# Stablemax cross-attention: one head's 1/(1+r) moved to GpSimd, three heads' max(x,0) to ScalarE

## The edit

- The query projection is scaled by -0.25 instead of 0.25, so that the banks hold -x.
- VectorE makes 1+r of heads 0 and 1, then, once ScalarE has read banks 2 and 3, 1+r of heads 2 and 3, then max(x,0) of head 0.
- ScalarE makes max(x,0) of heads 2 and 3 as soon as the scores are there, that of head 1 once VectorE has made its first instruction, then, once VectorE has made its second, Ln and Exp of heads 0 to 2.
- GpSimd raises head 3 of `low` to the power -1 in place, element by element against a tile of -1, between its other jobs, whose order is laid out by quads.

```diff
+            nc.gpsimd.memset(minus[:], -1.0).then_inc(minus_set, 1)
+            def power(n):
+                pool.wait_ge(neg_ready, 2 * (n + 1))
+                nc.gpsimd.tensor_tensor(low[n % RING][:, 3], low[n % RING][:, 3], minus[:], ALU.pow).then_inc(power_ready, 1)
...
+            for b in range(-3, B):
+                for quad in range(QUADS4):
+                    if known(b):
+                        power(QUADS4 * b + quad)
+                    if quad == 1 and known(b + 3):
+                        normalise(b + 3)
+                    if quad == 2 and known(b + 1):
+                        spread(b + 1)
+                    if quad == 2 and known(b + 2):
+                        add_bias(b + 2)
...
             def elementwise(n):
-                act.wait_ge(neg_ready, n + 1)
+                act.wait_ge(sc_raw, n + 1)
                 if n >= RING:
                     act.wait_ge(pv_raw, n - RING + 1)
-                nc.scalar.activation(flat(high[n % RING][:, 2:4]), t["psum"][:, 2:4, :].rearrange("p r s -> p (r s)"), ACT.Relu).then_inc(upper_ready, 1)
-                nc.scalar.activation(flat(low[n % RING][:]), flat(low[n % RING][:]), ACT.Ln, bias=1.0).then_inc(ln_ready, 1)
+                nc.scalar.activation(flat(high[n % RING][:, 2:4]), t["psum"][:, 2:4, :].rearrange("p r s -> p (r s)"), ACT.Relu, scale=-1.0).then_inc(upper_ready, 1)
+                act.wait_ge(neg_ready, 2 * n + 1)
+                nc.scalar.activation(flat(high[n % RING][:, 1:2]), bank[1][:], ACT.Relu, scale=-1.0).then_inc(middle_ready, 1)
+                act.wait_ge(neg_ready, 2 * (n + 1))
+                nc.scalar.activation(flat(low[n % RING][:, 0:3]), flat(low[n % RING][:, 0:3]), ACT.Ln).then_inc(ln_ready, 1)
                 act.wait_ge(ln_ready, n + 1)
-                nc.scalar.activation(flat(low[n % RING][:]), flat(low[n % RING][:]), ACT.Exp, scale=-1.0).then_inc(low_ready, 1)
+                nc.scalar.activation(flat(low[n % RING][:, 0:3]), flat(low[n % RING][:, 0:3]), ACT.Exp, scale=-1.0).then_inc(low_ready, 1)
...
-                nc.vector.tensor_scalar(flat(low[n % RING][:]), HEADS4.rearrange("p r s -> p (r s)"), -1.0, 0.0, ALU.mult, ALU.max).then_inc(neg_ready, 1)
-                nc.vector.tensor_scalar(flat(high[n % RING][:, 0:2]), HEADS4[:, 0:2, :].rearrange("p r s -> p (r s)"), 0.0, None, ALU.max).then_inc(high_ready, 1)
+                nc.vector.tensor_scalar(flat(low[n % RING][:, 0:2]), HEADS4[:, 0:2, :].rearrange("p r s -> p (r s)"), 0.0, 1.0, ALU.max, ALU.add).then_inc(neg_ready, 1)
+                dve.wait_ge(upper_ready, n + 1)
+                nc.vector.tensor_scalar(flat(low[n % RING][:, 2:4]), HEADS4[:, 2:4, :].rearrange("p r s -> p (r s)"), 0.0, 1.0, ALU.max, ALU.add).then_inc(neg_ready, 1)
+                nc.vector.tensor_scalar(flat(high[n % RING][:, 0:1]), bank[0][:], -1.0, 0.0, ALU.mult, ALU.max).then_inc(high_ready, 1)
```

More of the change, by code:

```diff
@@ L1657, in layer1_stablemax @@
         u = [sb(f"u{k}", [P, QUADS4, S]) for k in SIDES]
-        rec = sb("rec", [P, TB, XH])
+        rec, minus = sb("rec", [P, TB, XH]), sb("minus", [P, TB, S])
         cn, oT = sb("cn", [P, TB, D]), sb("oT", [P, DC, S])
-        names = ("w_in", "consts", "bo_raw", "bo_set", "z", "zT_raw", "zT", "q_raw", "q", "sc_raw", "neg", "high", "upper", "blank", "ones", "v",
+        names = ("w_in", "consts", "bo_raw", "bo_set", "z", "zT_raw", "zT", "q_raw", "q", "sc_raw", "neg", "high", "upper", "middle", "power", "minus", "blank", "ones", "v",
                  "ln", "low", "pv_raw", "u", "uT_raw", "rec", "cn", "T_raw", "oT", "o_raw", "bo_added", "x_done")
-        (w_in, consts, bo_raw, bo_set, z_ready, zT_raw, zT_ready, q_raw, q_ready, sc_raw, neg_ready, high_ready, upper_ready, blank, ones, v_ready,
+        (w_in, consts, bo_raw, bo_set, z_ready, zT_raw, zT_ready, q_raw, q_ready, sc_raw, neg_ready, high_ready, upper_ready, middle_ready, power_ready, minus_set, blank, ones, v_ready,
          ln_ready, low_ready, pv_raw, u_ready, uT_raw, rec_ready, cn_ready, T_raw, oT_ready, o_raw, bo_added, x_done) = (sem(n) for n in names)
@@ L1699, in _ @@
                 nc.gpsimd.memset(vx[k][:, :, :, XD:XD + 1], 1.0).then_inc(ones, 1)
[L1700 to L1707, removed]
-                if b > 1:
[L1709 to L1717, removed]
+            nc.gpsimd.memset(minus[:], -1.0).then_inc(minus_set, 1)
@@ new lines, in power, with normalise @@
+            def power(n):
+                pool.wait_ge(neg_ready, 2 * (n + 1))
+                nc.gpsimd.tensor_tensor(low[n % RING][:, 3], low[n % RING][:, 3], minus[:], ALU.pow).then_inc(power_ready, 1)
+            def normalise(b):
+                if b > 1:
+                    pool.wait_ge(zT_raw, b - 1)
+                for c in range(TB):
+                    n = b * TB + c
+                    nc.gpsimd.tensor_scalar(z[b % 2][:, c, :], t["X"][:, n, :], t["mean"][:, n:n + 1], t["rstd"][:, n:n + 1],
+                                            ALU.subtract, ALU.mult).then_inc(z_ready, 1)
@@ new lines, in spread, with add_bias @@
+            def spread(b):
+                pool.wait_ge(v_in[b % 2], 16 * (b // 2 + 1))
+                if b > 1:
+                    pool.wait_ge(pv_raw, QUADS4 * (b - 1))
+                nc.gpsimd.tensor_copy(vx[b % 2][:, :, :, 0:XD], v[b % 2][:].rearrange("p n (h e) -> p n h e", h=XH)).then_inc(v_ready, 1)
+            def add_bias(b):
+                x = t["X"][:, b * TB:(b + 1) * TB, :]
+                pool.wait_ge(z_ready, (b + 1) * TB)
+                pool.wait_ge(bo_set, 1)
+                nc.gpsimd.tensor_tensor(x, x, bo[:, None, :].to_broadcast([P, TB, D]), ALU.add).then_inc(bo_added, 1)
@@ L1719, in _ @@
+            pool.wait_ge(minus_set, 1)
+            for b in range(-3, B):
[8 more added lines that the diff above has]
+                        add_bias(b + 2)
         @block.scalar
@@ L1743, in scores @@
                     pe.wait_ge(high_ready, n)
-                    pe.wait_ge(upper_ready, n)
+                    pe.wait_ge(middle_ready, n)
                 for c2 in range(TB):
@@ L1771, in weighted @@
                 pe.wait_ge(high_ready, n + 1)
-                pe.wait_ge(upper_ready, n + 1)
+                pe.wait_ge(middle_ready, n + 1)
+                pe.wait_ge(power_ready, n + 1)
                 if quad == 0:
@@ L1871, in queries @@
                 dve.wait_ge(q_raw, b + 1)
-                nc.vector.scalar_tensor_tensor(qT[b % 2][:], halves(Q), 0.25, bq4[:, :, None].to_broadcast([P, DC, S]), ALU.mult, ALU.add).then_inc(q_ready, 1)
+                nc.vector.scalar_tensor_tensor(qT[b % 2][:], halves(Q), -0.25, bq4[:, :, None].to_broadcast([P, DC, S]), ALU.mult, ALU.add).then_inc(q_ready, 1)
             def weighted(b, quad):
@@ L1903, in _ @@
             ch.did(nc.vector.tensor_copy(bvb[:], cols[:, 2, :, None].to_broadcast([P, DC, P])))
-            ch.did(nc.vector.tensor_scalar(bq4[:], cols[:, 0, :], 0.25, None, ALU.mult))
+            ch.did(nc.vector.tensor_scalar(bq4[:], cols[:, 0, :], -0.25, None, ALU.mult))
             ch.see()
```

## What the kernel has to compute

```python
def stablemax(x):
    s = jnp.where(x >= 0, x + 1.0, 1.0 / (1.0 - x))
    return s / jnp.sum(s, axis=-1, keepdims=True)

scores = jnp.einsum('bhqd,bhkd->bhqk', q, k) / np.sqrt(HD)
attn = stablemax(scores)
context = jnp.einsum('bhqk,bhkd->bhqd', attn, v)
```

## Where the time went without the edit

| what | value |
|---|---|
| time, median of 3 | 3254.55 us |
| profiled execution: its time, its span | 3256.03 us, 3254.3 us |
| busy, share of the span: TensorE, VectorE, ScalarE, GpSimd | 85%, 64%, 50%, 21% |
| 2200 to 2700 us, busy in each 100 us: TensorE, VectorE, ScalarE, GpSimd | 90, 96, 96, 21 to 23 us |
| granted TensorE clock, 2200 to 2700 us | 1.00 |
| first r instruction to last (128 of them) | 2135.9 to 2760.7 us |

### One profiled run, no edit

The page is one execution under the profiler, slowest core; times in us unless marked ns, Lnnn a source line. Parts: engine busy times, 40 slices in busy tenths (PEclk is TensorE's granted clock), DMA queues, the critical chain, the costliest instruction groups (busy, mean ns, idle before and its releaser), DMA issues. The chain is left out here.

```text
span 3254.3 us, 58324 instructions
## 1 busy us (share of the span) xinstructions
PE 2758.7 (85%) x20822; PEld 2106.1 (65%) x20823; DVE 2090.2 (64%) x3807; ACT 1630.1 (50%) x2796; POOL 696.9 (21%) x674
## 2 busy tenths in 40 slices
PE   4999879996767699999969999879999898377799
PEld 2777654443656588888857777645555555255688
DVE  4555548887322331111169999879999999788544
ACT  1333347785222122222236666579999999288000
POOL 0101103444445200000143332032222220000600
PEclk9999989998888899999979999989999999699899
DMA  3000062222645444444321110011111110044554
GB/s 123 1 1 1 5 228 88 80 80 70 241 156 171 159 143 144 142 142 142 113 78 39 40 38 28 1 42 27 28 28 28 28 29 19 28 180 189 198 189 146
DMA packets 132285, 293.65 MB, mean 90 GB/s; under 512 B 20976, under 2 KB 58864, under 8 KB 123376
## 3 DMA queue, kind: packets, MB, share of 16 engines
q1 hardware_dynamic: 105328, 230.04, 21.3%
q0 software_dynamic: 18048, 52.45, 4.9%
q10 hardware_dynamic: 8704, 8.39, 0.7%
HBM read 185.95 MB, written 104.86 MB: 89 GB/s over the span
## 5 line engine op out<-in xcount | busy, mean ns | idle before, releaser
L1234 ACT ACTIVATE cx_h<-bank,c_b 128x256 f32<-128x256 f32 x288 | 120.7, 470 | 410.4 <-PE bank L1189 410.4
L1855 DVE TENSOR_SCALAR e_low<-bank 128x2048 f32<-128x2048 f32 x128 | 293.3, 2291 | 28.6 <-PE bank L1748 28.6
L1189 PE MATMUL bank<-cx_zT,cx_w 128*128 128x256 f32 x1152 | 262.4, 381 | 2.5 <-DMA cx_w<-cw_dram 1.7
L1200 PE MATMUL bank<-c_w,cx_h 128*128 x1152 | 260.4, 379 | 0.0
L1730 ACT ACTIVATE e_low<-e_low 128x2048 f32<-128x2048 f32 x128 | 244.7, 1912 | 4.1
L1728 ACT ACTIVATE e_low<-e_low 128x2048 f32<-128x2048 f32 x128 | 243.6, 1903 | 0.0
L1189 PEld LDWEIGHTS bank<-cx_zT,cx_w 128*128 128x128 f32 x1152 | 220.0, 191 | 33.3 <-DMA cx_w<-cw_dram 2.1
L2207 PE MATMUL bank<-wout,fd_q 128*128 128x256 f32 x1024 | 223.3, 381 | 19.4 <-DVE fd_q L2226 19.4
L1200 PEld LDWEIGHTS bank<-c_w,cx_h 128*128 128x128 f32 x1152 | 213.4, 190 | 26.1
L2207 PEld LDWEIGHTS bank<-wout,fd_q 128*128 128x128 f32 x1024 | 195.9, 191 | 46.7 <-DVE fd_q L2226 19.7
L1748 PE MATMUL bank<-e_qT,e_kT 32*128 32x256 f32 x2048 | 147.4, 401 | 68.7 <-DVE e_high L1856 67.9
(11 more groups left out here) (358 smaller groups left out, 6375.4 us busy)
## 6 DMA issues: line engine op xcount, KB each, us to landing
cx_w<-cw_dram SPq DMA_DIRECT2D x72, 512.0 KB, 3.3
hidden<-fu_h SPq DMA_DIRECT2D x32, 1024.0 KB, 3.9
fd_h<-hidden SPq DMA_DIRECT2D x32, 1024.0 KB, 5.0
cx_rows<-expert_rows SPq DMA_DIRECT2D x72, 256.0 KB, 3.4
slot_y<-cx_y POOLq DMA_DIRECT2D x72, 256.0 KB, 2.6
X<-x_dram SPq DMA_DIRECT2D x4, 2048.0 KB, 18.1
g_cT<-ctxT_dram SPq DMA_DIRECT2D x32, 256.0 KB, 5.1
queries<-g_qT SPq DMA_DIRECT2D x32, 256.0 KB, 5.7
```

The source lines that it names most:

```text
L1189: last = nc.tensor.matmul(H[k][f // 2][:, (f % 2) * GROUP_ROWS:(f % 2 + 1) * GROUP_ROWS], w1[k][:, c, f * P:(f + 1) * P], zT[k][:, c, :], ...
L1200: last = nc.tensor.matmul(Y[k][:, n * D:(n + 1) * D], h[k][:, f, n * P:(n + 1) * P], w2[:, bass.ds(e, 1), f, :].rearrange("p o d -> p (o d ...
L1855: nc.vector.tensor_scalar(flat(low[n % RING][:]), HEADS4.rearrange("p r s -> p (r s)"), -1.0, 0.0, ALU.mult, ALU.max).then_inc(neg_ready, 1)
```

## On the chip

Change in run time: +307.7%.

The kernel takes 13,263.77 us (median of 10 runs, 13,262.8 to 13,265.93) against 3254.25 us before (median of 10): 4.077 times as long, 95% interval 4.073 to 4.081, or 10,009.5 us more.

A forecast was written before the change was run, and what follows sets the result against it. ScalarE's order of waits was taken as the bound: Relu 1.02, VectorE's clip 1.21, Ln 1.46, Exp 1.46, handoffs 0.05, about 5.2 us a step; 0.3 over 4.90, times 128 steps, adds 38 us: 3293 us, 8 in 10 between 3278 and 3390.

The forecast's parts named there:

- The price of the power: GpSimd's power on head 3: no row has one, an add takes 1.28 us; hidden up to about 4.1 us.
- What a slower power would do: Above about 4.1 us for the power, GpSimd sets the step and each further microsecond costs 128 us.
- ScalarE's detour: ScalarE's Ln waits for VectorE's second clip, which waits for ScalarE's Relu: about 5.2 us a step, 38 us more in all.
- The way to a faster end: ScalarE's idle 0.6 us closes, only its work of about 4.4 us a step counts: 64 us less, 3190 us; faster 0.08.
- Sizes of ScalarE's and VectorE's instructions: ScalarE passes: 1.46 us for 1536 elements, 0.58 for 512; VectorE's clips fall from 3.5 to about 3.1 us a step.
- The chances: For the whole kernel: faster by over 0.2% 0.08, within 0.2% 0.04, slower by over 0.2% 0.88.

## Afterwards

### Why the prediction was wrong

The main cause of the outcome is the price of the power on GpSimd. One instruction over 512 elements of each partition takes 82.155 us, 128 of them fill 10,514 us, and they run one after another with nothing but GpSimd's other jobs between them; the other engines wait for them. With a multiplication in place of the power, the same operands and waits, the instruction took 1.281 us and the kernel 3291.86 us; with the power over 256 elements it took 41.229 us and the kernel 8021.99 us. (The first leaves out that head's 1/(1+r), the second half of it.)

- **The price of the power: the step that failed.** The prediction said that no row has a power, set beside it an add of 512 elements at 1.28 us, let the power stay hidden up to about 4.1 us, and left what lies above to the tail of a range that ended at 3390 us. So the sum of 3293 us counted the power as hidden, at nothing, without a row for it. An end at 3390 allows a power of about 4.9 us; the measured one is 17 times that. The add was no price for it: a multiplication over the same operands takes as long as the add (1.281 us), while the power takes 0.160 us for each element of a partition, 64 times the multiplication.
- **What a slower power would do: right.** The prediction said that above 4.1 us GpSimd sets the step and each further microsecond costs 128 us. GpSimd's other jobs were put at 1.08 us a step, so by that rule 3293 + 128 x (82.15 + 1.08 - 5.2) = 13,281 us; measured were 13,264. The mechanism was there, the price put into it was not.
- **ScalarE's detour: right, but hidden by the power.** With the power in place it set nothing: ScalarE waited 5601.7 of 6000 us for TensorE's scores. The prediction said that Ln has to wait for a VectorE clip that itself waits for ScalarE's Relu, 5.2 us a step and 3293 us in all. With the multiplication in place of the power the step took 5.21 us and the kernel 3291.86; that this lies within 2 us of the forecast is in part chance, as its runs lie between 3288 and 3296. ScalarE's idle time ahead of Ln was put at 0.6 us and measured at 0.80. With Ln and Exp moved one step later the wait of 0.80 us ahead of Ln fell to nothing and the kernel took 3232.05. With ScalarE making all four heads' reciprocals again and no power, the step was 6.06 us and the kernel took 3399.51; the same reckoning gave 6.1 us and 3408.
- **The way to a faster end: its size was off.** The prediction said that if ScalarE's idle time closed, only its work of 4.4 us a step would count, 3190 us. With the multiplication, and Ln and Exp moved one step later, the idle time ahead of Ln did close, but the step was 4.76 us and the kernel took 3232.05: in 500 us VectorE waited 39.3 us for TensorE's scores and TensorE 32.1 us for VectorE's max(x,0).
- **Sizes of ScalarE's and VectorE's instructions: right.** Expected were 1.46 us for a ScalarE pass of 1536 elements and 0.58 for one of 512; measured 1.48 and 0.59 to 0.60. VectorE's clips sum to 1.22 + 1.21 + 0.68 = 3.1 us, as expected.
- **The chances: right in direction only.** Slower had 0.88, mainly for the detour's 38 us, which are 0.4% of what was lost. That the direction came true through the power was luck.

The Trainium skill, "GPSIMD Engine Reference", section 4.1, puts GpSimd at about half of VectorE's speed for elementwise adds and multiplications of two inputs. The trace agrees for the multiplication: 1.281 us for 512 elements, against 0.680 for VectorE's addition of two inputs of 512, one of them out of PSUM. By that ratio and the 0.680 us, an operation of this class would take about 1.4 us on GpSimd, which is an estimate; the power with its 82.155 us does not belong to it.

### What to carry to other kernels

An operation that no row of a profile shows has no price, and a cheap operation of the same shape on the same engine does not give it one: here a power cost 64 times a multiplication. Measure the single instruction first; a span four times as long hung on one number. Apart from that, when two engines read the same banks in turn, follow the order on each engine: an engine that hands a buffer over and then waits for what the other makes of it stands idle for what its own work does not fill of the other's pass (here 0.80 us of a clip of 1.23), unless work of another step is put in between (here 60 us less). And ask what a move brings when its price is hidden: with the multiplication in the power's place the change as laid out still lost 40 us, and with Ln and Exp moved as well it gained 19 us, 0.6%.

### What the runs showed of the hardware

**A power on GpSimd takes 0.160 us for each element of a partition**, in proportion to the count: 41.229 us for 256, 82.155 for 512, over 128 partitions in float32. The durations of the 128 instructions, each over other data, lie between 82.138 and 82.214 us. The exponent was -1 throughout; whether another one costs as much is not shown.

**TensorE fell to the lower clock level while it waited.** The stretches of after (from:to, length, busy us and count of TensorE, its weight loads, VectorE, ScalarE and GpSimd, then TensorE's granted clock, DMA share and GB/s):

```profile
0.00:2000.00 2000.00, 1716.91 (x10878) 1348.25 (x10880) 1065.83 (x2573) 799.62 (x1958) 496.81 (x502) 0.95 0.31 99
...
2136.00:12700.00 10564.00, 825.56 (x7105) 466.95 (x7104) 556.82 (x759) 586.73 (x512) 10560.53 (x249) 0.54 0.01 2
```

In the stage the granted clock is 0.54, near the lower of its two levels (1.2 of 2.4 GHz), after idle times of some 77 us in each step, and a matmul with the values takes 632 ns; with the multiplication in place of the power the clock was 0.99 and the same matmul took 385. This costs nothing in the stage, since GpSimd starts its next power without waiting for TensorE: it was idle ahead of one of the 128 powers, for 3.5 us, and that was for VectorE's clip. The Trainium skill, "TensorE: Matmul & The Clock Gate", Part 1, states that the array is passed half of the clock's pulses when it has been idle, and all of them when busy; the trace agrees (0.54 against 0.99).
